# Gated attention: weight centring moved to VectorE, weight scaling to ScalarE, one row scaling for two normalisations, input quantised in quarters

**Profiler page.** One profiled execution on the slowest core, in us unless ns is written; L12 is line 12 of the kernel. 1 busy time (PEld: TensorE's weight loads), 2 busy tenths in 40 slices (PEclk: granted clock), 3 DMA queues, 4 the chain that ended last, 5 costly groups with the idle time before them and its releaser, 6 DMA issues. The chain is left out here.

```text
span 1095.5 us, 19221 instructions
## 1 busy us (share of the span) xinstructions
PE 930.4 (85%) x6926; PEld 766.9 (70%) x6928; DVE 738.0 (67%) x1179; ACT 551.7 (50%) x1629; POOL 382.8 (35%) x544
## 2 busy tenths in 40 slices
PE   1247998988899989954899999995999999699997
PEld 1237898878888888954677777774666665477776
DVE  6464878878797978766544544445688888666653
ACT  1535686867686877732433333323455555233332
POOL 5163648484737464311432222202001110323130
PEclk9978999999999999976699999998799998799999
DMA  3100101011010100004111111001000000110001
GB/s 138 39 1 1 59 2 59 24 37 59 1 59 1 59 2 21 2 1 146 72 46 47 46 47 46 3 0 58 1 1 0 0 0 1 58 58 29 29 0 39
DMA packets 10775, 35.34 MB, mean 32 GB/s; under 512 B 1232, under 2 KB 5328, under 8 KB 8400
## 3 DMA queue, kind: packets, MB, share of 16 engines
q1 hardware_dynamic: 10560, 34.38, 8.8%
q10 hardware_dynamic: 144, 0.03, 0.0%
HBM read 33.36 MB, written 1.05 MB: 31 GB/s over the span
## 5 line engine op out<-in xcount | busy, mean ns | idle before, releaser
L212 PE MATMUL ps<-wt_hi,xq 128*128 128x256 f32 (+1 forms) x512 | 126.4, 282 | 31.6 <-DVE xq L93 31.5
L212 PEld LDWEIGHTS ps<-wt_hi,xq 128*128 128x128 f32 x512 | 101.2, 198 | 35.1 <-issue 27.0
L212 PE MATMUL ps<-wt_lo,xq 128*128 128x256 f32 (+1 forms) x512 | 125.2, 285 | 0.0
L354 ACT ACTIVATE square<-ps 128x128 bf16<-128x128 f32 x384 | 101.1, 296 | 41.7 <-PE ps L212 41.2
L1517 ACT ACTIVATE ca_probs<-ps 128x512 f32<-128x512 f32 x128 | 69.5, 595 | 82.6 <-PE ps L1437 82.6
L1103 POOL TENSOR_TENSOR moe_w_lo<-moe_w_all,moe_w_hi 128x384 fp32r<-128x384 f32 x48 | 54.8, 1179 | 135.4 <-ACT moe_w_hi L1204 135.4
L212 PEld LDWEIGHTS ps<-wt_lo,xq 128*128 128x128 f32 x512 | 101.0, 197 | 0.0
L510 POOL TENSOR_TENSOR rstd<-rstd,half_neg 128x6 f32<-128x6 f32 x64 | 95.7, 1495 | 5.0
L1577 DVE TENSOR_REDUCE context_mx<-ps 128x4 f32<-128x1024 f32 x64 | 76.9, 1201 | 26.5 <-PE ps L1409 26.5
L354 ACT ACTIVATION_READ_ACCUMULATOR square<-ps 128x1 f32 x384 | 85.8, 227 | 0.0
L375 ACT ACTIVATE kT<-ps,vec 128x128 f32<-128x128 f32 x128 | 51.9, 461 | 67.0 <-PE ps L224 66.9
(11 more groups left out here) (218 smaller groups left out, 2656.9 us busy)
## 6 DMA issues: line engine op xcount, KB each, us to landing
moe_w_all<-in_experts SPq DMA_DIRECT2D x8, 1152.0 KB, 5.2
w_in<-in_wt SPq DMA_DIRECT2D x8, 1024.0 KB, 5.8
wp_in<-in_wp SPq DMA_DIRECT2D x8, 512.0 KB, 3.6
ffn_codes<-in_codes SPq DMA_DIRECT2D x8, 384.0 KB, 3.1
ffn_w_scales<-in_code_scales SPq DMA_DIRECT2D x8, 384.0 KB, 3.7
x_rows<-in_x SPq DMA_DIRECT2D x2, 512.0 KB, 4.6
ctx_in<-in_ctxT SPq DMA_DIRECT2D x1, 1024.0 KB, 8.7
context_rows<-in_ctx SPq DMA_DIRECT2D x1, 1024.0 KB, 10.9
```

Of the source, the lines that this page charges most:

```text
L212: last = mm(ps[:, first + bank, col:col + width], left[:, c, tokens], w[:, c, wcol:wcol + width], start=(j == 0), stop=(j == len(steps) - 1))
L354: last = nc.scalar.activation(square[:, i % 2, j, :], ps[:, bank, (j % 4) * P:(j % 4) * P + P], ACT.Square, scale=float(HD) ** -0.5, accum ...
```

**Old kernel.**

- time, median of 3 runs: 1097.26 us (1096.51 to 1098.26)
- profiled execution, its own time: 1097.61 us
- its span: 1095.5 us
- TensorE matmuls busy: 930.4 us (85%)
- VectorE busy: 738.0 us (67%)
- ScalarE busy: 551.7 us (50%)
- GpSimd busy: 382.8 us (35%)
- mean granted TensorE clock: 0.942 of full speed

**Computes.**

```python
x = x + jnp.tanh(g_xattn[0]) * _L0_xattn_ref(_layernorm(x, axis=-1), ctx_2048, ...)

def _L0_xattn_ref(hidden_states, cond, ...):
    ln_out = _ln(hidden_states, ln_w, ln_b)          # a second normalisation of each row
    q = _fp8_linear_pertensor(ln_out, wq, wq_scale, q_in_scale).reshape(b, s, g, hpg, d)
    q = _ln(q, qln_w, qln_b)
    k = _ln(_fp8_linear_pertensor(ln_out, wk, wk_scale, k_in_scale).reshape(b, s, g, d), kln_w, kln_b)
    v = _fp8_linear_pertensor(ln_out, wv, wv_scale, v_in_scale).reshape(b, s, g, d)
    core = _gqa(q, k, v).reshape(b, s, nh * d)
    qx = _ln(_fp8_linear_pertensor(ln_out, wqx, wqx_scale, qx_in_scale).reshape(b, s, g, hpg, d), qxln_w, qxln_b)
    kx, vx = jnp.split(jnp.einsum('bsi,oi->bso', cond, w_kv_x), 2, axis=-1)
    kx = _ln(kx.reshape(b, sc, g, d), kxln_w, kxln_b)
    xout = _gqa(qx, kx, vx.reshape(b, sc, g, d)).reshape(b, s, nh * d)
    catq = _div_clamp_fp8(jnp.concatenate([core, xout], axis=-1), proj_smooth)
    return jnp.einsum('bsi,oi->bso', catq, wproj) * (proj_in_scale * proj_w_scale)

def _fp8_linear_pertensor(x, wq, w_scale, in_scale):
    xq = _div_clamp_fp8(x, in_scale)                 # clip, round to bf16, then to fp8
    return jnp.einsum('bsi,oi->bso', xq * in_scale, wq) * w_scale
```

**Change tried.**

- GpSimd no longer centres or scales weights. VectorE centres a chunk in one instruction with the mean broadcast (centre_weights). The scales go into the split: ScalarE multiplies by them while it writes the high part, and VectorE while it forms the low part, each in five pieces of columns (W_BLOCKS) where it had one instruction per chunk.
- The rows are normalised once: since the first normalisation leaves variance v/(v+eps), the two factors are one power of v(1+eps)+eps^2.
- The input is transposed, scaled and quantised by quarters of 256 tokens with both channel chunks, and a projection of unit 0 or 1 waits for its own quarter. The first three quarters are scaled ahead of the units, the fourth inside unit 0 on ScalarE.
- In the units, the chunks' splits stand at other places in the lists of ScalarE and VectorE.

```diff
-def row_rstd(nc, pool, mv, rstd, half_neg, stats_in, s0, chain, c0, halves=(0, 1)):
...
-        nc.gpsimd.tensor_scalar(rstd[:, cols], mv[:, cols, 1], 1.0, EPS, ALU.mult, ALU.add).then_inc(chain, 1)
+        nc.gpsimd.tensor_scalar(rstd[:, cols], mv[:, cols, 1], *((1.0 + EPS, EPS * EPS) if twice else (1.0, EPS)), ALU.mult, ALU.add
+                                ).then_inc(chain, 1)
...
-        scaled16 = sb("scaled16", [P, 2, 4, 512], BF16)
-        power16 = sb("power16", [P, 4, 512], BF16)
+        scaled16 = sb("scaled16", [P, 2, CH, 4, 256], BF16)
+        power16 = sb("power16", [P, CH, 4, 256], BF16)
...
-        ROW_BANKS = (0, 1, 6, 7)
+        ROW_BANKS = (4, 5, 6, 7)
+        W_BLOCKS = ((slice(0, 256), 0), (slice(256, 512), 1), (slice(512, 640), 2), (slice(640, 896), None), (slice(896, 1024), 3))
...
-                if i == 0 and h < 2:
-                    pe.wait_ge(s["quantised"], CH * h + CH)
+                if i % 2 == 0 and h < 2:
+                    pe.wait_ge(s["quantised"], 2 * h + i // 2 + 1)
...
             def scores(u, r):
+                if 2 * u + r == 0:
+                    pe.wait_ge(s["affine_done"], 4 * CH)
...
             pe.wait_ge(s["ident_in"], 16)
-            for j in range(2 * CH):
-                half, c = divmod(j, CH)
-                pe.wait_ge(s["row_normed"], TILES + 4 * half + 4)
-                for t in range(4):
-                    last = nc.tensor.transpose(ps[:, ROW_BANKS[j], t * P:t * P + P],
-                                               h_rows[:, half * 4 + t, c * P:c * P + P], ident[:])
+            for q in range(4):
+                pe.wait_ge(s["row_normed"], 2 * q + 2)
+                for c in range(CH):
+                    for t in range(2):
+                        last = nc.tensor.transpose(ps[:, ROW_BANKS[q], c * 256 + t * P:c * 256 + t * P + P],
+                                                   h_rows[:, 2 * q + t, c * P:c * P + P], ident[:])
                 last.then_inc(s["rows_turned"], 1)
             pe.wait_ge(s["c_low"], CH)
-            pe.wait_ge(s["affine_done"], CH)
...
         def _(act):
             def weights_high(g, c):
                 act.wait_ge(s["wt_centred"], CH * g + c + 1)
-                nc.scalar.copy(wt_hi[:, g % 2, c, :], w_in[:, c, :]).then_inc(s["wt_hi_done"], 1)
+                for cols, kind in W_BLOCKS:
+                    scale = 1.0 if kind is None else w_scale[:, CH * kind + c:CH * kind + c + 1]
+                    last = nc.scalar.activation(wt_hi[:, g % 2, c, cols], w_in[:, c, cols], ACT.Copy, scale=scale)
+                last.then_inc(s["wt_hi_done"], 1)
             def output_weights_high(g):
...
                     exponent(h - 1, 0)
...
                     take(h - 2, 1)
-                if h % 2 == 1 and g + 1 < GROUPS:
-                    weights_high(g + 1, 0)
...
                     keys(h, 1)
                 if h % 2 == 1 and g + 1 < GROUPS:
                     weights_high(g + 1, 1)
+                if h % 2 == 0 and h > 0 and g + 1 < GROUPS:
+                    weights_high(g + 1, 0)
+                if h == 0:
+                    scale_rows(3)
                 if here:
...
                     copy_values(h, 2)
...
                     keys(h, 2)
                     keys(h, 3)
+                if h == 0:
+                    weights_high(1, 0)
                 if h % 2 == 1 and g < GROUPS:
                     output_weights_high(g)
...
             for c in range(CH):
                 nc.scalar.copy(ctx_hi[:, c, :], ctx_in[:, c, :]).then_inc(s["c_high"], 1)
+            act.wait_ge(s["params_ready"], 6)
+            def scale_rows(q):
+                act.wait_ge(s["rows_turned"], q + 1)
+                if q > 0:
+                    act.wait_ge(s["scaled"], 8 * q)
+                for c in range(CH):
+                    nc.scalar.activation(lnT[:, c * 256:c * 256 + 256], ps[:, ROW_BANKS[q], c * 256:c * 256 + 256], ACT.Identity,
+                                         bias=vec[:, V_LNB + c:V_LNB + c + 1], scale=vec[:, V_LNW + c:V_LNW + c + 1]
+                                         ).then_inc(s["affine_done"], 1)
+                if q >= 2:
+                    act.wait_ge(s["quantised"], q - 1)
+                for c in range(CH):
+                    act.wait_ge(s["affine_done"], CH * q + c + 1)
+                    for t in range(4):
+                        nc.scalar.activation(scaled16[:, q % 2, c, t, :], lnT[:, c * 256:c * 256 + 256], ACT.Copy,
+                                             scale=r_in[:, CH * t + c:CH * t + c + 1]).then_inc(s["scaled"], 1)
+            scale_rows(0)
             for c in range(CH):
                 weights_high(0, c)
-            act.wait_ge(s["params_ready"], 6)
-            for j in range(2 * CH):
-                half, c = divmod(j, CH)
-                act.wait_ge(s["rows_turned"], j + 1)
-                if j > 0:
-                    act.wait_ge(s["scaled"], 4 * j)
-                nc.scalar.activation(lnT[:], ps[:, ROW_BANKS[j], :], ACT.Identity, bias=vec[:, V_LNB + c:V_LNB + c + 1],
-                                     scale=vec[:, V_LNW + c:V_LNW + c + 1]).then_inc(s["affine_done"], 1)
-                act.wait_ge(s["affine_done"], j + 1)
-                if j >= 2:
-                    act.wait_ge(s["quantised"], j - 1)
-                for t in range(4):
-                    nc.scalar.activation(scaled16[:, j % 2, t, :], lnT[:], ACT.Copy, scale=r_in[:, CH * t + c:CH * t + c + 1]
-                                         ).then_inc(s["scaled"], 1)
+            scale_rows(1)
+            scale_rows(2)
...
         @block.gpsimd
         def _(pool):
-            def centre_weights(g, c):
-                pool.wait_ge(s["wt_summed"], CH * g + c + 1)
-                nc.gpsimd.tensor_scalar(w_mean[:, c, :], w_mean[:, c, :], 1.0 / HD, None, ALU.mult).then_inc(s["wt_mean"], 1)
-                pool.wait_ge(s["wt_mean"], CH * g + c + 1)
-                for blk, scale in enumerate((0, 0, 2, 2, 4, None, None, 6)):
-                    cols = w_in[:, c, blk * P:blk * P + P]
-                    mean = w_mean[:, c, blk:blk + 1] if blk < CENTRED else None
-                    factor = None if scale is None else w_scale[:, scale + c:scale + c + 1]
-                    if blk < CENTRED and scale is not None:
-                        last = nc.gpsimd.tensor_scalar(cols, cols, mean, factor, ALU.subtract, ALU.mult)
-                    elif blk < CENTRED:
-                        last = nc.gpsimd.tensor_scalar(cols, cols, mean, None, ALU.subtract)
-                    elif scale is not None:
-                        last = nc.gpsimd.tensor_scalar(cols, cols, factor, None, ALU.mult)
...
-            row_rstd(nc, pool, mv, row_std, k.half_neg, s["stats_done"], 0, s["row_std_done"], 1)
-            row_rstd(nc, pool, mv, row_std, k.half_neg, s["stats_done"], 2 * TILES, s["row_std_done"], 5)
-            pool.wait_ge(s["params_ready"], 6)
-            for c in range(CH):
-                centre_weights(0, c)
+            row_rstd(nc, pool, mv, row_std, k.half_neg, s["stats_done"], 0, s["row_std_done"], 1, twice=True)
...
             def rstd_of(h, i):
...
                     rstd_of(h, 1)
...
-                if h % 2 == 0 and g + 1 < GROUPS:
-                    centre_weights(g + 1, 0)
                 if here:
...
-                if h % 2 == 0 and g + 1 < GROUPS:
-                    centre_weights(g + 1, 1)
...
         def _(dve):
             def quantise_rows(j):
-                half, c = divmod(j, CH)
...
-                dve.wait_ge(s["scaled"], 4 * j + 4)
+                dve.wait_ge(s["scaled"], 8 * j + 8)
                 if j > 0:
                     dve.wait_ge(s["quantised"], j)
-                round_to_fp8(nc, chain, scaled16[:, j % 2], power16[:], xq[:, :, c, half * 512:half * 512 + 512])
+                round_to_fp8(nc, chain, scaled16[:, j % 2], power16[:], xq[:, :, :, j * 256:j * 256 + 256].rearrange("p k c n -> p c k n"))
             def sum_weights(g, c):
...
                 nc.vector.tensor_reduce(w_mean[:, c, :], w_in[:, c, 0:CENTRED * P].rearrange("p (b d) -> p b d", b=CENTRED),
                                         AX.X, ALU.add).then_inc(s["wt_summed"], 1)
+            def centre_weights(g, c):
+                dve.wait_ge(s["wt_summed"], CH * g + c + 1)
+                rows = w_in[:, c, 0:CENTRED * P].rearrange("p (b d) -> p b d", b=CENTRED)
+                nc.vector.scalar_tensor_tensor(rows, w_mean[:, c, :].unsqueeze(2).broadcast_to([P, CENTRED, HD]), -1.0 / HD, rows,
+                                               ALU.mult, ALU.add).then_inc(s["wt_centred"], 1)
             def weights_low(g, c):
                 dve.wait_ge(s["wt_hi_done"], CH * g + c + 1)
-                nc.vector.tensor_tensor(wt_lo[:, g % 2, c, :], w_in[:, c, :], wt_hi[:, g % 2, c, :].bitcast(F32), ALU.subtract
-                                        ).then_inc(s["wt_lo_done"], 1)
+                for cols, kind in W_BLOCKS:
```

(54 more changed lines are left out.)

**Predicted.** In steady units it took TensorE, busy 91.76 of 100 us, as the bound, leaving at most 4 us a pair. 1097.3 less 29 (opening and unit 0) and 8 (steady units) gave about 1060 us, range 1043 to 1075.

**Effect.** Run time went down by 3.8%.

The changed kernel takes 1055.84 us (median of four runs, 1055.09 to 1056.55), the kernel before 1097.76 us on the same chip: a ratio of 0.9619, 95% interval 0.9602 to 0.9635, 41.9 us less. The prediction was 1060 us, within 1043 to 1075. The granted clock does not explain the gain: an execution of the changed kernel at a mean of 0.941 took 1056.5 us, the kernel before at 0.942 took 1097.6.

The account below looks back on a forecast made before the run.

Parts of the forecast that it names:

- The first projection: Opening of gated attention: first quarter scaled at 18 us, then 11.3 us to TensorE's first projection at 29.5, 18 us earlier.
- Unit 0: First projection to unit 1's first rstd: 32 us instead of 43, without GpSimd's centring and with fewer quantisations, 11 saved.
- Steady units: Seven later pairs: even units fall to the odd length or below, net 1.2 us a pair, 8 us in all.
- the work that came to VectorE: Steady pairs of units: VectorE gains about 3 us of work a pair, set against the even unit's gain.
- the second low part: Steady units: the second weights_low now stands between queries(h, 2) and the next projection; no separate size given.
- The way to the other side: Steady pairs: added VectorE work and late weights_low stretch each by over 4 us, ending near 1100 us; slower 0.03.

**Why the prediction was right.**

The forecast said 1060 us (1043 to 1075) with 0.95 on faster; the kernel went from 1097.8 to 1055.8 us, 41.9 us less. In what follows a unit is one of 8 head groups for half of the tokens, four tiles with an rstd each on GpSimd; a pair is an even unit, in which GpSimd used to centre weights, and an odd one. The opening ends with the first projection, unit 0 with unit 1's first rstd. The weights and the context are split into a high and a low part; the old pieces of the input are four of one channel chunk by 512 tokens.

**The main cause** is that preparing the weights left GpSimd. With that part alone on the old kernel the time was 1071.1 us, 25.2 us less than the old kernel beside it; with that part alone undone in the new kernel it was 1076.5 us, 20.6 more than the new one. So it is 60% of the gain by the one count and half by the other. Input in quarters is 11.3 us (1067.1 us with the old pieces), one normalisation instead of two 7.0 us (1062.8 us with two). Built up in the order weights alone, weights and one normalisation (the new kernel with the old pieces), all three, the first projection, unit 1's first rstd and the last sum of gated attention in the traces divide it so:

| us saved by | opening | unit 0 | rest of gated attention |
|---|---|---|---|
| weights off GpSimd | 8.1 | 4.0 | 11.9 |
| one normalisation, and the new order of the opening | 5.1 | 1.7 | 0.4 |
| quarters | 5.1 | 5.4 | 0.8 |

The new order is that of two lists: ScalarE scales the first piece ahead of the weights' high parts, and VectorE forms ctx_lo, the low part of the context, behind those of the weights. No run changed it alone. The shares of the opening depend on the order of building up: taken back singly from the new kernel, the weights cost 3.3 us there, the second normalisation 6.3, the old pieces 5.1; in unit 0 5.2, 0.9 and 5.4.

**The first projection was put at 29.5 us, 18 earlier; it came at 29.18.** The prediction added up the first quarter scaled at 18 us and 11.3 us on VectorE (one quantisation, low parts, ctx_lo). The first quarter was ready at 17.8 us and VectorE took 11.4 us from there, without a pause. What it had partly wrong is why the first scaling came so late before. It saw GpSimd's centring; but the scaling waited for it only by way of ScalarE's list, where the weights' high parts stood first. ScalarE's timeline of the kernel before:

```profile
23.91 1.04 ACT L334 CAST wt_hi<-w_in 128x1024 fp32r<-128x1024 f32 x1 [10.41 <-POOL w_in L486]
29.30 1.04 ACT L334 CAST wt_hi<-w_in 128x1024 fp32r<-128x1024 f32 x1 [4.34 <-POOL w_in L486]
30.26 0.77 ACT L458 ACTIVATE lnT<-ps,vec 128x512 f32<-128x512 f32 x1
```

In the new kernel with centring put back on GpSimd, but the scaling ahead of the high parts, the first quarter was ready at 18.2 us, and the first projection came at 32.51. So there it was the new order that let the scaling go, and centring on VectorE was worth 3.3 us, by way of the second chunk's low part. Where only the weights were moved, with the old order, the two normalisations and the two quantisations, the first projection came at 39.36 us: behind one wait stood the next.

**Unit 0 was put at 32 us instead of 43; it took 32.0.** Both reasons given, GpSimd's centring and the additional quantisations, were real. The centring stood before the third rstd: in the new kernel with the weights put back, that rstd started at 57.48 us, the instant the centring ended, and unit 0 took 37.2 us. And unit 1's first projection waited for a second quantisation: TensorE sat idle 5.39 us for it in the kernel before and 5.87 us in the new one with the old pieces put back, where unit 0 took 37.4 us; in the new kernel it does not wait. Of the 11 us, 8.8 are idle time of TensorE (17.1 to 8.3 us); the other 2.2 are its own work, at a granted clock of 0.84 instead of 0.72, which the prediction had not separated.

**Steady units were put at 1.2 us a pair, 8 us in all; they gave 1.85 a pair, and all that follows unit 1's first rstd became 13.1 us shorter.** This is the term that was mis-sized, and it makes up the 4 us by which the forecast was too high. The mechanism was right, an even unit freed of the centring against added work on VectorE and ScalarE: an even unit became 2.1 us shorter (26.20 to 24.09), an odd one 0.26 longer. For the net 1.2 the prediction gave no sum. But the work that came to VectorE was put at about 3 us a pair and was 2.1 (42.16 to 44.24 us busy), and the second low part, feared ahead of the next projection, made its weight load wait only 1.1 us a pair. Some 0.6 us of the 13.1 is not the change's: one pair of the kernel before took 51.72 us at a granted clock of 0.97.

**What held an even unit up was the order of GpSimd's list, not a shared resource.** Spare work of the size of the old weight preparation, given to GpSimd in the new kernel, brought a pair from 49.31 to 51.52 us where half of it stood ahead of an even unit's third rstd, as the centring had, and to 49.86 us where all of it stood after the fourth. VectorE was busy 1.1 us a pair longer in both.

**The way to the other side did not come about.** Pairs stretched by over 4 us would have needed VectorE to become the limit. It rose to 89.08 of 100 us busy, but TensorE stood at 92.85. VectorE took over 2.1 us a pair, while its wait for rstd fell by 1.8 us (4.2 to 2.4; before, 2.92 us of it in one stretch of an even unit), so most of the new work took the place of waiting.

**What to carry to other kernels.**

An engine that is busy for 60% of a stage, as GpSimd was here, can hold everything up if one long job stands in its list ahead of a short one that others wait for; look for an instruction with no idle time before it whose inputs were ready long ago, then move the long job behind it or to another engine. Where a stage starts late behind several serial steps, sum the whole chain, since removing the first wait uncovers the next: here three parts gave 5 to 8 us each of one opening when made one after the other, and cost 3 to 6 us each when taken back singly. Cut the input to what the first consumer needs: a quarter in place of a half saved one quantisation ahead of each of the first two units.

**What was not expected of the hardware.**

A GpSimd memset held one of VectorE's row scalings up for about 1.6 us. By the view of this one line in the changed kernel (minimum, median and maximum in ns), one of eight equal instructions took five times as long as the others:

```profile
L83 DVE TENSOR_SCALAR h_rows<-x_rows,mv,row_std x8: 394/402/1993, 8.8 to 12.7; 128x256 f32<-128x256 f32 x8
```

GpSimd's memset of the accumulator ran just then, as its timeline says:

```profile
9.50 1.81 POOL L497 MEMSET acc<- 128x2048 f32 x1
```

The eight took 4.24 us, where they take 2.67 us in the kernel before, with no memset beside them. With two normalisations put back the memset came beside the second row scaling instead: that took 3.78 us and the first 2.67. In the changed kernel it cost nothing, as VectorE then waited 1.05 us for ScalarE. Where the same memset ran beside a reduction and, in part, the centring (the weights moved alone on the old kernel), these kept their 0.94 and 0.96 us:

```profile
16.19 1.81 POOL L485 MEMSET acc<- 128x2048 f32 x1
16.62 0.94 DVE L546 TENSOR_REDUCE w_mean<-w_in 128x6 f32<-128x768 f32 x1
...
17.59 0.96 DVE L552 SCALAR_TENSOR_TENSOR w_in<-w_mean,w_in 128x768 f32<-128x768 f32 x1
```

The other way round, in the new kernel with the weights put back on GpSimd, its five two-scalar instructions on one chunk took 8.59 us beside VectorE's fp8 rounding, and 3.90 us undisturbed. The Trainium skill, in "SBUF — State Buffer", section "SBUF: two separate sides", says that VectorE and GpSimd share a pair of ports as a lock held for a whole instruction, so that the other one blocks; that VectorE takes it in its two-port modes, or with two SBUF inputs only against a GpSimd instruction that reads SBUF. These rows agree, as far as they go: the held-up scaling, the slowed GpSimd instructions, and the centring with two inputs that a memset, which reads nothing, left alone. Whether the scaling ran in such a two-port mode no row shows.

The clock moved without a change in the work: in the new kernel with spare work on GpSimd behind the rstd, a pair of units took 49.86 us at a granted clock of 1.00 and 51.56 us at 0.97, with the same 499 matmuls. 1.00 is the upper level, 2.4 GHz, throughout; 0.97 holds a little of the lower, 1.2 GHz. A difference of 1 us a pair must therefore be read at equal clock.
